# Register arithmetic in place of loaded offsets for the scatter products of a graph network

## The edit

`route_phase` loads row 2 of the routing table, the number of each step's edge tile, into `routes`, in place of rows 0 and 1, the two offsets. TensorE loads eight numbers a slice, not sixteen. Before each step's matmul it forms the ring's offset as (tile mod 64) times 128 and PSUM's as ((8j + k - tile) mod 16) times 128. At a stage's start four banks are cleared, not three.

```diff
-            for k in range(2):
-                sp.dma_start(c["routes"][0:1, :, k, :], s["rtab"][k:k + 1, 0:SLICES * SPAN]
-                             .rearrange("k (j h) -> k j h", h=SPAN)).then_inc(rows_in, 16)
+            sp.dma_start(c["routes"][:, :, :], s["rtab"][2:3, 0:SLICES * SPAN]
+                         .rearrange("k (j h) -> k j h", h=SPAN)).then_inc(rows_in, 16)
...
-            sp.wait_ge(rows_in, 64)
+            sp.wait_ge(rows_in, 48)
...
-        _, offsets = self.ph.nc.values_load_multi_w_load_instructions(
-            self.c["routes"][0:1, bass.ds(j, 1), :, :].rearrange("p j k h -> p (j k h)"),
-            engines=[mybir.EngineType.PE], min_val=0, max_val=(RING - 1) * D,
-            skip_runtime_bounds_check_because="a count modulo the ring, times 128")
-        outs = [self.ph.nc.s_assert_within(v, 0, (4 * Q - 1) * P, skip_runtime_bounds_check_because=
-                "a count modulo 16, times 128") for v in offsets[SPAN:]]
+        _, tiles_of = self.ph.nc.values_load_multi_w_load_instructions(
+            self.c["routes"][0:1, bass.ds(j, 1), :].rearrange("p j h -> p (j h)"),
+            engines=[mybir.EngineType.PE], min_val=0, max_val=ET - 1,
+            skip_runtime_bounds_check_because="the number of an edge tile")
         te.wait_ge(self.rows_done, far)
         for half in range(2):
             te.wait_ge(self.pick_done, i * 2 + (half + 1))
             for h in range(SPAN // 2):
                 k = half * (SPAN // 2) + h
-                last = te.matmul(self.sums[:, bass.ds(outs[k], P)], self.pick[:, k], self.ring[:, bass.ds(offsets[k], D)],
+                row = (tiles_of[k] % RING) * D
+                out = ((j * SPAN + k + tiles_of[k] * -1) % (4 * Q)) * P
+                last = te.matmul(self.sums[:, bass.ds(out, P)], self.pick[:, k], self.ring[:, bass.ds(row, D)],
                                  start=False, stop=False, skip_group_check=True)
             last.then_inc(self.half_done, 1)
...
-        for n in range(3):
+        for n in range(4):
             self.clear(te, Block(n, 0, n))
```

More of the change, by code:

```diff
@@ L1355, in _ @@
             last.then_inc(near_done, 1)
-            dve.wait_ge(rows_in, 64)
+            dve.wait_ge(rows_in, 48)
             dve.tensor_copy(n8f[:, :], n8[:, :]).then_inc(n8_done, 1)
@@ L2112, in build @@
         c["rdt"] = ph.sb("rdt", [P, ET])
-        c["routes"] = ph.sb("routes", [1, SLICES, 2, SPAN], I32)
+        c["routes"] = ph.sb("routes", [1, SLICES, SPAN], I32)
         c["far"] = ph.sb("far", [1, SLICES], I32)
```

## The program it belongs to

```python
h = jnp.maximum(_layernorm(x), 0.0)
# layer 1
agg = jax.ops.segment_sum(x[src] * edge_weight[:, None], dst, num_segments=n)
agg = agg / jnp.maximum(deg, 1.0)[:, None]
out = x + alpha * (agg @ W.T + b)
# layer 2, called twice, batch norm and ReLU between
msg_sum = jax.ops.segment_sum(x[src], dst, num_segments=n)
agg = msg_sum / jnp.maximum(deg, 1.0)[:, None]
out = agg @ Wl + x @ Wr + b
```

## Baseline

| | |
|---|---|
| median of three runs | 6099.84 us |
| profiled execution, its own time | 6103.65 us |
| span of its trace | 6101.9 us |
| TensorE matmul busy | 3864.9 us, 63% |
| VectorE busy | 3730.2 us, 61% |
| GpSimd busy | 3634.3 us, 60% |
| products in weigh (line 1539), busy | 283.8 us |
| TensorE idle just before them | 329.7 us, 290.3 of it ended by VectorE's weigh_pick |
| products in close, busy | 326.5 us |
| TensorE idle just before them | 249.2 us, 162.8 of it ended by VectorE's close_pick |
| norm, 3350 to 3950 us, TensorE busy | 600.00 of 600.00 us, granted clock 1.00 |
| norm, products of one slice at 3604.16 us | 16 matmuls, 1.95 us |

### Profiler output for the unedited kernel

The page is one execution under the profiler, slowest core; times in us unless marked ns, Lnnn a source line. Parts: engine busy times, 40 slices in busy tenths (PEclk is TensorE's granted clock), DMA queues, the critical chain, the costliest instruction groups (busy, mean ns, idle before and its releaser), DMA issues. The chain is left out here.

```text
span 6101.9 us, 100647 instructions
## 1 busy us (share of the span) xinstructions
PE 3864.9 (63%) x18860; PEld 2816.5 (46%) x18861; DVE 3730.2 (61%) x11376; ACT 2406.6 (39%) x5930; POOL 3634.3 (60%) x3636
## 2 busy tenths in 40 slices
PE   1998133333333332665668999997556669888887
PEld 1888122222222221554556777775445535444444
DVE  3988266776777675766662333332666557777676
ACT  1999134344344442443333333332211124343333
POOL 2554677777777773433555222343746767777776
PEclk9999567676666666887878999999666689899888
DMA  3776245445445455444445444443666524444444
GB/s 68 263 273 243 86 140 150 133 150 153 130 143 152 126 130 89 128 133 128 133 115 144 125 127 123 133 129 86 132 119 128 111 73 131 114 123 117 114 109 105
DMA packets 909685, 809.57 MB, mean 133 GB/s; under 512 B 145622, under 2 KB 729101, under 8 KB 909214
## 3 DMA queue, kind: packets, MB, share of 16 engines
q1 hardware_dynamic: 769886, 568.71, 32.9%
q0 software_dynamic: 109664, 216.26, 14.5%
q10 hardware_dynamic: 29664, 20.26, 1.9%
HBM read 467.77 MB, written 360.11 MB: 136 GB/s over the span
## 5 line engine op out<-in xcount | busy, mean ns | idle before, releaser
L859 PE MATMUL relate_pm<-relate_mk,const_Wrel 128*128 128x512 f32 x1616 | 759.8, 626 | 93.4 <-DVE relate_mk L765 93.4
L1486 POOL DMA_INDIRECT norm_ring<-t_h,const_gidx x391 | 390.9, 1000 | 628.8 <-PE norm_sums L1539 471.4
L834 PE MATMUL attend_pr<-const_ident,attend_run 128*128 128x128 f32 x400 | 100.5, 399 | 1042.0 <-DVE attend_run L777 1042.0
L1486 POOL DMA_INDIRECT weigh_ring<-t_h,const_gidx x391 | 378.9, 969 | 491.1 <-PE weigh_sums L1539 295.4
L1486 POOL DMA_INDIRECT close_ring<-t_mix,const_gidx x391 | 393.5, 1006 | 302.6 <-PE close_sums L1539 118.6
L722 POOL DMA_INDIRECT relate_got<-t_state,relate_gi x416 | 479.1, 1152 | 149.7 <-issue 123.2
L834 PEld LDWEIGHTS attend_pr<-const_ident,attend_run 128*128 128x128 f32 x400 | 64.5, 198 | 1066.7 <-DVE attend_run L777 916.7
L765 DVE SCALAR_TENSOR_TENSOR relate_mk<-relate_marks,relate_ehT 128x512 f32<-128x512 uint8 x808 | 500.2, 688 | 62.2 <-ACT relate_ehT L822 43.4
L859 PEld LDWEIGHTS relate_pm<-relate_mk,const_Wrel 128*128 128x128 f32 x1616 | 318.0, 202 | 466.6 <-issue 302.2
L722 POOL DMA_INDIRECT attend_got<-t_node,attend_gi x416 | 428.3, 1030 | 161.2 <-issue 156.7
L734 POOL DMA_INDIRECT t_sums<-relate_row,relate_si x392 | 449.3, 1146 | 122.8 <-issue 118.2
(11 more groups left out here) (292 smaller groups left out, 10094.8 us busy)
## 6 DMA issues: line engine op xcount, KB each, us to landing
t_node<-enter_hp SPq DMA_DIRECT2D x97, 512.0 KB
t_state<-close_xo SPq DMA_DIRECT2D x97, 260.0 KB
relate_x<-t_state SPq DMA_DIRECT2D x97, 260.0 KB
t_sums<-const_zeros SPq DMA_DIRECT2D x97, 258.0 KB
attend_ag<-t_sums SPq DMA_DIRECT2D x97, 258.0 KB
relate_ag<-t_sums SPq DMA_DIRECT2D x97, 258.0 KB
enter_x<-in_x_dram SPq DMA_DIRECT2D x97, 256.0 KB
t_nodeq<-enter_hq SPq DMA_DIRECT2D x97, 256.0 KB
```

Of the source, the lines that this page charges most:

```text
L834: last = te.transpose(self.pr[g.half % len(self.pr)][:, q * P:(q + 1) * P], self.run[:, g.half, q * P:(q + 1) * P], self.c["ident"][:, :])
L859: te.matmul(self.pm[g.half % len(self.pm)][:, :], self.c["Wrel"][:, r, :], self.mk[:, r % self.MK], start=r == 0, stop=r == self.R - 1).th ...
L1486: pl.indirect_dma_start(out=self.ring[:, (t % RING) * D:(t % RING + 1) * D], out_offset=None, in_=self.table[:, :], in_offset=bass.Indirec ...
```

## Measured

New time over old: 1.0258, so slower.

The changed kernel takes 6259.5 us (median of four runs, 6254.46 to 6264.45) against 6101.49 us for the kernel before beside it: 158 us more, a ratio of 1.0258 (95% interval 1.0241 to 1.0276).

What follows compares the result with a forecast made beforehand. It took VectorE's picks to bound weigh, TensorE norm, and the routes load most of close's slices. Close's -25 us, norm's +5 and weigh's +5 summed to -15 us, giving 6085 us, range 6045 to 6180.

Steps and rivals of the forecast that it cites:

- The load's saving: Scatter stages: loading eight fewer numbers saves about 0.43 us a slice, 42 us a stage if all is on the path.
- three quarters of close's slices: Close: the routes load comes last before the products in perhaps three slices of four, so 25 us net are gained.
- the saving is hidden where TensorE is busy without a gap: Norm: TensorE is busy without a gap, so an earlier load gains nothing there.
- the price of the arithmetic per tile: Before each tile's products: 90 ns more; norm's tiles at 0.25 us just match TensorE's 0.244, some 5 us lost.
- The sentence on the other side: Norm: arithmetic of 0.2 us or more extra per tile loses some 100 us, about 6180; slower by over 0.2% had 0.34.
- a slice's first tile: Close: arithmetic delays only the first tile, 0.09 us against the load's 0.43 us saved, in three slices of four.
- weigh 5 us in all: Weigh: no gain from the load, as VectorE's picks ended most idle time; some 5 us lost from later first products.
- The fourth clearing matmul: At each stage's start: together with one load less in the routing, under 1 us.

## Review

### Why the prediction was wrong

The main cause of the 158 us is the added register arithmetic on TensorE's own sequencer. In the trace its register loads, fused register instructions and branches follow one another without overlap, and the matmuls are handed over between them. With the arithmetic alone (sixteen numbers still loaded) the kernel took 6390.66 us, 288 us over the kernel before; with the shorter load on top, which is the change, 6259.5 us.

**The load's saving was about right by itself, but its worth depends on the rest.** The prediction took 53 ns for each loaded number, 0.43 us a slice, counted it in three quarters of close's slices (some 32 us before the arithmetic's share, 25 net) and nowhere else. Measured were 64 ns and 0.51 us. A kernel with the shorter load and no added arithmetic, in which a constant tile stands in for the ring's rows, took 6066.17 us, 37 us less than the kernel before; in its trace close gains 25 us and norm 15, though that profiled execution was 17 us under the median. The view that the saving is hidden where TensorE is busy without a gap held: over 50 slices in the middle of norm a slice took 11.54 us with either load. Most of norm's gain came in its last 27 slices, where TensorE had idle time (busy 180.5 of the last 200 us before the change); the prediction had read the middle of norm for the whole. With the arithmetic in place the same shorter load was worth 131 us (6390.66 against 6259.5), since the sequencer was then the bound. The sum of separate terms could not show that.

**The failed step is the price of the arithmetic per tile.** The prediction took 90 ns more per tile, by analogy with the longest fused instruction nearby (146 ns), as one longer instruction in place of one of 55 ns. The compiler made two, of 98 and 94 ns, followed by some 59 and 79 ns before the next one starts. Within a half slice tiles went from 0.133 to 0.330 us apart, 0.197 more, over twice the estimate. TensorE takes 0.223 us for a tile at full clock (the prediction's 0.244 divided the duration of 16 overlapping matmuls by 8); the estimate had put the sequencer at 0.25, just even, and the measurement put it clearly beyond. Eight tiles cost 1.58 us a slice, the load gave back 0.51. The sentence on the other side named this case (0.2 us or more a tile, about 6180 us, by way of norm), but it was priced in norm alone and the range ended at 6180.

The Trainium skill bears on this in "Perfetto Trace Analysis", section "Sequencer-only Instruction (DRAIN, etc)": the profiler reports only the execution, while fetch, decode and the push of semaphores stay outside the reported time. The trace agrees: an instruction shown with 98 ns is followed by the next 157 ns after its start, one of 94 ns, behind which a matmul is also handed over, by the next after 173 ns. A second instruction costs more than its reported duration.

**The sum also asked the wrong question in close and weigh.** It charged close only 0.09 us for a slice's first tile, in three slices of four, and weigh 5 us in all. But a sequencer that finishes late with a slice is late with all that stands behind it: the branches, the next two loads, the next slice's first product. Close lost 71.8 us, more than norm's 67.8, and weigh 16.6 where 5 were counted. In close, TensorE's waits ended by nothing that the profile shows rose from 14.7 to 76.6 us while those ended by VectorE's picks fell from 162.8 to 98.9: the sequencer became the last to be ready in a part of the slices, while GpSimd's gathers (110.3 us) and VectorE's picks remained it in others. The Trainium skill says in "Perfetto Trace Analysis", section "Sequencer Loop", that the sequencer pushes engine instructions into a queue and executes control instructions itself. The trace agrees: in a norm slice of the changed kernel the sequencer was 1.2 us ahead of the first product and 0.4 us ahead of the last.

**The arithmetic does not cost only by standing between the products.** With no arithmetic and eight more numbers loaded, 0.51 us a slice, the kernel took 6169.92 us, 67 us more. With the ring's modulo alone, tiles 0.177 us apart and so faster than TensorE's 0.223, it took 6139.39 us, 44 more. For each microsecond of sequencer time a slice these are 131 and 122 us, nearly the same for a load ahead of the products and for arithmetic between them. With all the arithmetic moved ahead of the slice's waits, and one instruction of 55 ns between the products as before, the kernel took 6766.23 us. The moved arithmetic needed more instruction time (the stretch from load to last tile rose from 3.58 to 5.12 us), and in norm each slice's first product came on average 2.2 us later than in the kernel before. Moving it is therefore no remedy, but this run alone does not separate place from amount. In norm as a whole the change shows in three places: per slice the eight tiles took 0.33 us longer, the step from the last product to the next matmul 0.31 and the one before the first product 0.08 (means, worked out from the starts in the traces).

**The clock is not the main cause.** In the middle of norm the granted clock was 1.00 before and after, and the slice still grew from 11.54 to 12.06 us; with sixteen numbers loaded on top it grew to 12.57, by as much as the load (0.51 us), again at 1.00. In close the kernel with the arithmetic and sixteen numbers was granted 0.63, nearly the 0.64 of the kernel before, and close took 131 us longer. What stays open is a smaller share. In close the granted clock was 0.64 before and 0.60 after, in norm's last 213 us 0.90, where it had been 0.98 in the last 200, and a product takes 275 ns at one level (2.4 GHz) and 421 at the other (1.2 GHz). No run held the clock fixed while the sequencer's time was changed, so how much the lower clock adds there isn't separated. In the kernel with the arithmetic moved ahead the clock fell to 0.90 in norm, and its 671 us are more than the sequencer's time explains. The fourth clearing matmul is one of 0.39 to 0.63 us in each stage and explains nothing.

### What to carry to other kernels

Count the sequencer of an engine as a resource of its own: for each pass of a loop, add up from start to start its register loads, fused register instructions, branches and issues, and compare the sum with the engine's own time for the pass. Ask how much the sequencer has to spare: in the middle of norm 0.36 us more a slice cost 0.01 us, while 1.11 us more cost 0.52, and the next 0.51 us cost 0.51.

A loaded register cost 64 ns here (1106 - 594 over 8), and the arithmetic that replaced eight of them cost three times what it saved. Its two parts are not alike. The ring's modulo and multiply alone cost 44 ns a tile (0.177 - 0.133 us), less than a loaded number; the rest of the 197 ns, 153, is by difference that of PSUM's offset, with the second instruction that came with it. When idle time before an engine turns from a named engine to "issue", look at its sequencer; moving the register work elsewhere in the same stream did not help here.

### What the runs showed of the hardware

- A register load on TensorE's sequencer took 306 ns for one number, 594 for eight, 1106 for sixteen and 1621 for twenty-four: about 64 ns for each further number beyond eight.
- A fused register instruction has no fixed price. Those in front of a product took 37 ns (one plain offset), 55 (two), 98 (two, one with modulo and multiply), and 98 and 94 as a pair with the difference and both modulos; in the other forms of the same arithmetic single ones took up to 243 ns. From one's end to the next one's start 58 to 59 ns pass, and 78 to 79 where a matmul is handed over between them, after instructions of 173 and of 37 ns alike.
- Rewriting the arithmetic with one modulo and two multiplies fewer made a tile dearer, 0.347 in place of 0.330 us: the pair of 98 and 94 ns became one of 173 and 37.
- In the middle of norm, at a granted clock of 1.00, 0.51 us more of register load a slice cost 0.13 us in the kernel before and 0.51 us in the kernel with the arithmetic.
